# Second layer's edges: the index staging moves to the end of ScalarE's turn, and GpSimd waits for it alone

**Profile.** The page is one execution under the profiler, slowest core; times in us unless marked ns, Lnnn a source line. Parts: engine busy times, 40 slices in busy tenths (PEclk is TensorE's granted clock), DMA queues, the critical chain, the costliest instruction groups (busy, mean ns, idle before and its releaser), DMA issues. The chain is left out here.

```text
span 5700.6 us, 58915 instructions
## 1 busy us (share of the span) xinstructions
PE 2159.9 (38%) x11058; PEld 1171.7 (21%) x11198; DVE 3755.8 (66%) x6910; ACT 2772.9 (49%) x6222; POOL 3238.1 (57%) x2987
## 2 busy tenths in 40 slices
PE   2979999975000000000210000000055566665554
PEld 1445555533000000000110000000033333333332
DVE  5657777745687777777756787777755555555554
ACT  2768888843676667677321222222143333333332
POOL 5688888863665555555266666666314444444443
PEclk7999999988555555555565555555577777777777
DMA  9955656663465555566445555555412222222221
GB/s 320 321 97 105 109 105 108 109 130 95 140 240 211 203 201 214 203 220 233 162 153 164 184 189 189 184 194 182 144 38 74 73 73 71 64 70 65 72 73 60
DMA packets 305268, 832.36 MB, mean 146 GB/s; under 512 B 64550, under 2 KB 197174, under 8 KB 295811
## 3 DMA queue, kind: packets, MB, share of 16 engines
q1 hardware_dynamic: 123708, 565.99, 26.7%
q0 software_dynamic: 172208, 260.10, 20.7%
q10 hardware_dynamic: 9238, 5.24, 0.4%
HBM read 378.43 MB, written 452.66 MB: 146 GB/s over the span
## 5 line engine op out<-in xcount | busy, mean ns | idle before, releaser
L2542 POOL DMA_INDIRECT arena<-table,arena x622 | 593.0, 953 | 759.7 <-ACT arena L2569 577.8
L694 POOL DMA_INDIRECT tab<-arena x560 | 887.3, 1584 | 219.3 <-issue 131.2
L2624 PE MATMUL psum<-arena 128*128 (+2 forms) x4023 | 787.4, 350 | 541.6 <-issue 488.7
L1666 PE MATMUL psum<-ident,arena 128*128 128x128 f32 x15 | 3.7, 428 | 2580.6 <-DVEq L1694 2580.6
L2039 POOL DMA_INDIRECT arena<-table,arena x784 | 751.8, 959 | 372.5 <-issue 240.5
L835 PE MATMUL psum<-arena 128*128 128x512 bf16 (+1 forms) x4592 | 933.8, 353 | 6.2
L1415 POOL DMA_INDIRECT arena<-table,arena x588 | 580.5, 987 | 442.4 <-issue 197.4
L2624 PEld LDWEIGHTS psum<-arena 128*128 (+1 forms) x4050 | 412.7, 102 | 912.9 <-issue 676.3
L1666 PEld LDWEIGHTS psum<-ident,arena 128*128 128x128 f32 x15 | 2.7, 213 | 2581.3 <-DVEq L1694 2581.0
L835 PEld LDWEIGHTS psum<-arena 128*128 128x128 bf16 x4704 | 431.0, 98 | 466.5 <-issue 12.1
L1477 ACT ACTIVATE arena<-arena 128x128 f32<-128x128 f32 x1344 | 424.5, 389 | 210.3 <-issue 171.3
(11 more groups left out here) (425 smaller groups left out, 5521.5 us busy)
## 6 DMA issues: line engine op xcount, KB each, us to landing
rows<-arena SPq DMA_DIRECT2D x56, 3808.0 KB
arena<-seg_rows SPq DMA_DIRECT2D x112, 896.0 KB
rows<-arena SPq DMA_DIRECT2D x56, 1008.0 KB
rows<-arena SPq DMA_DIRECT2D x56, 896.0 KB
seg_rows<-arena SPq DMA_DIRECT2D x40, 896.0 KB
arena<-table,arena POOLq DMA_INDIRECT x1994
arena<-src_lanes SPq DMA_DIRECT2D x56, 448.0 KB
seg_rows<-arena SPq DMA_DIRECT2D x8, 1792.0 KB
```

Of the source, the lines that this page charges most:

```text
L694: eng.indirect_dma_start(out=m.tabs[j], out_offset=bass.IndirectOffsetOnAxis(ap=idx[g][:, k:k + 1], axis=0), in_=rows[g][:, k, 0:D], in_of ...
L2542: eng.indirect_dma_start(out=feat[h][:, j, :], out_offset=None, in_=m.table3, in_offset=bass.IndirectOffsetOnAxis(ap=idx[h][:, j:j + 1], a ...
L2624: t = eng.matmul(found[:, c:c + w], part[:, bass.ds(g * (TOGETHER * D) + n * D, D)], hot_cols[:, bass.ds(g * (TOGETHER * BATCH) + n * BATC ...
```

**Starting point.**

| what | value |
|---|---|
| median of 3 runs | 5708.22 us (5698.92 to 5721.61) |
| profiled execution's own time | 5702.35 us |
| its span | 5700.6 us |
| busy in the span: VectorE, GpSimd, ScalarE, TensorE | 66%, 57%, 49%, 38% |
| the stage's gathers (L1415), first to last | 1399.3 to 2694.2 us |
| ScalarE's column products into SBUF (L1477), 1344 of them | 424.5 us busy, 210.3 us idle before them |

**Reference program.**

```python
for r in range(R):
    mask = (edge_type == r)[:, None]
    h = (x @ W[r]).reshape(N, H, D)
    e_src = jnp.einsum('ehd,hd->eh', h[src], attn_src[r])
    e_dst = jnp.einsum('ehd,hd->eh', h[dst], attn_dst[r])
    e = jax.nn.leaky_relu(e_src + e_dst, negative_slope=NEG_SLOPE)
    e_for_max = jnp.where(mask, e, -1e+30)
    e_max = jnp.maximum(jax.ops.segment_max(e_for_max, dst, num_segments=N), 0.0)
    e_exp = jnp.where(mask, jnp.exp(e - e_max[dst]), 0.0)
    e_sum = jax.ops.segment_sum(e_exp, dst, num_segments=N)
    alpha = e_exp / (e_sum[dst] + 1e-08)
    msg = alpha[:, :, None] * h[src]
    out_rel = jax.ops.segment_sum(msg, dst, num_segments=N)
    out = out + out_rel.reshape(N, H * D)
```

**Patch.** ScalarE's copy of a half's indices (`idx`, four halves ahead) goes from the head of `exponentials` to the end of a turn, behind all the column products of the half whose feature buffer the gather will fill. There ScalarE itself waits for its own products (`masked`) and for VectorE's three columns (`direct`), and no longer for the landing of the features. GpSimd drops its waits for `masked` and `direct` and waits for the staged indices alone.

```diff
@@ gpsimd
                     for k in range(RING):
                         hold(eng, staged[k], i + 1)
-
-                        hold(eng, masked, masked_before(i, k) - (RING - 1) * MASKED1)
-                        hold(eng, direct, DIRECT * (nth(i, k) + 1))
                         for j in range(HALF):
                             eng.indirect_dma_start(out=feat[k][:, j, :], out_offset=None, in_=m.table1,
@@ scalar, exponentials(i, k)
-                    hold(eng, landed[k], 16 * HALF * (i + 1))
-                    eng.activation(idx[k], m.src_rel[:, edges(i, RING + k)], ACT.Copy).then_inc(staged[k], 1)
-
                     hold(eng, scored, SCORES1 * nth(i, k) + SCORES1 + 1)
@@ scalar, turn(i, last)
                         stage_keeps(*half(i, k + 1))
+
+                        eng.wait_ge(masked, masked_before(i, k) + MASKED1)
+                        eng.wait_ge(direct, DIRECT * (RING + nth(i, k) + 1))
+                        eng.activation(idx[k], m.src_rel[:, edges(i, RING + k)], ACT.Copy).then_inc(staged[k], 1)
                         eng.wait_ge(rows_free, nth(i, k) + 1)
                         fill((k - 1) % RING)
```

**Predicted.** Neither gathers nor one engine's busy time was taken as the bound, but ScalarE's slow steps and waits on its exponentials; -28 + 22 = -6 us gave about 5700 us, range 5645 to 5755 us.

**Effect.** Change in run time: -1.6%.

The changed kernel took 5615.52 us (median of 8 runs, 5614.01 to 5627.63) against 5704.62 us before in the same comparison: a ratio of 0.9843, 95% interval 0.9826 to 0.9859. That is 89 us less, outside the predicted range of 5645 to 5755 us.

What follows compares the result with a forecast made beforehand.

Steps and rivals of the forecast that it cites:

- The staging off the path to the exponentials: Second layer's edge stage, ScalarE: index staging no longer delays the exponentials, 1.4 us in each of 20 slow halves, 28 us gained.
- ScalarE's new wait for VectorE's columns: End of ScalarE's turn: in-order wait for VectorE's three direct columns, 1.1 us in each of 20 slow halves, 22 us lost.
- GpSimd's dropped waits: GpSimd ahead of a half's gathers: dropping its waits frees nothing, since gathers are no limit and GpSimd itself waits.
- the slow halves as given: Edge stage: quick halves of about 18 us alternate with slow ones of about 29 us; 20 slow halves estimated.
- gathers starting 0.2 to 0.5 us later: GpSimd in the edge stage: its gathers start 0.2 to 0.5 us later, which its idle time covers.
- shifted gathers might shorten the slow stretches: Gathers against state stores: could lengthen or shorten slow stretches, tens of microseconds either way; only widened the range.

**Why the prediction was wrong.**

**The main cause, which the prediction did not have.** The change made the kernel 89 us faster (5704.62 to 5615.52 us, ratio 0.9843) because it broke up long stretches in which ScalarE, VectorE and SyncE step on a common grid of about 0.70 us. (A half is 14 columns of edges; 56 halves make the stage.) Before, 22 such stretches had the start of a half's gathers inside and took 494 us; after, 7 took 118 us. VectorE's work in the stage stayed at 970 us while the stage went from 1283.2 to 1189.4 us. Two runs show that it matters when the gathers start: when nothing but a wait for the landing of the last half's gathers was added to the kernel before, no such stretch was left and the ratio was 0.9856 (0.9801 to 0.9911); when nothing but a clear of 0.96 us was put ahead of each half's gathers, it was 0.9871 (0.9837 to 0.9904). Over the eight traces, of the halves whose gathers start over 3 us after GpSimd is through with the last, 0 of 147 are slow (9 or more ScalarE steps on the grid within 21 us); from 1.7 to 3 us, 8 of 139; under 1.7 us, 73 of 114. Why gathers that start early keep the engines on that step is not shown.

**How the change gets there.** In two ways, and the runs show both. Gathers start later behind the last thing they need (VectorE's columns, ScalarE's products, GpSimd's own last gather), 1.51 us instead of 0.70 us on average, because ScalarE stages the indices only after it has seen the direct columns. And ScalarE's own wait there helps by itself: put alone into the kernel before it gave 0.9906 (0.9877 to 0.9935). Of the halves with less than 1.7 us between gathers, those in the three kernels where ScalarE waits are slow in 15 of 47, those in the kernel before, with the staging alone moved, or with the delay on GpSimd, in 58 of 67. By what way ScalarE's pause ends a stretch is not shown.

**The staging off the path to the exponentials, priced at 28 us gained.** Wrong. With the staging alone moved the kernel took 5738.37 us against 5724.1 us (1.0024, 0.9999 to 1.0049). The step counted one ScalarE step of 1.4 us in each slow half as time saved. But such a stretch lasts as long as the gathers that start in it, with or without that step: 23 of them had a start of gathers inside with the staging moved, 22 without.

**ScalarE's new wait for VectorE's columns, priced at 22 us lost in slow halves and at nothing in quick ones.** Wrong in place, and in sign as a whole. The wait is there, 55.3 us in all after the change, and in the half looked at the 20 products behind it went in 5.93 us without a gap and VectorE did not wait for its weights. Its cost is in the quick halves: the state store behind it lands later, and VectorE, which needs it landed before the first step of a half's sums, stood 105.1 us instead of 49.9 us there. The shorter halves took 20.4 to 20.7 us at the median in the three kernels in which ScalarE waits and gathers need not land first, and 19.1 to 19.2 us in the three in which it does not wait; in the changed kernel that is about 1.35 us in each of 35 halves, some 47 us. Even so the wait added alone made the kernel 48 us faster (5676.51 against 5724.1 us), with long halves down from 20 to 12.

**GpSimd's dropped waits, said to free nothing.** Not contradicted: with both put back the changed kernel still stood at 0.9864 (0.9809 to 0.9920), against 0.9843 without them. A cost of up to 0.8% is not excluded.

**The step that failed.** The prediction took the slow halves as given, about 20 of them (20 of 55 intervals were 25 us or longer, so the count was right), and shifted single steps within them. It saw quick and slow halves alternate, and GpSimd stand idle in between, but did not ask what started a slow one. It said that gathers starting 0.2 to 0.5 us later are covered by GpSimd's idle time; they came 0.8 us later, and a delay of 0.96 us alone, with no other edit, gave 72 us (5647.53 to 5575.56 us), more than any term of the sum. Its sentence that shifted gathers might shorten the slow stretches named the right thing but sized it too small, with tens of microseconds to either side and a range that ended at 5645 us; 15 of the 20 long halves went, about 132 us, against some 47 us that the other halves became longer.

**What to carry to other kernels.**

When a loop's steps alternate between quick and slow with the same work, look for what starts a slow one before pricing anything inside it: here it was mostly a half's gathers issued within 1.7 us of the last half's (73 of 114 such halves were slow, 8 of 286 others). A wait or a delay on an engine that is off the critical path can then be a gain, and the cheap test is to add one: a single wait for the landing of the last gathers gave 1.4% here, and on top of the change 2.2% in all. Where the stores of the same loop share the DMA queues, fix their order against the gathers too: where a store was issued within 0.9 us of a half's last gather, that gather landed some 6 us late.

**What the runs showed of the hardware.**

ScalarE, VectorE and SyncE can all slow to a common step of about 0.70 us while their instructions' own times stay the same (0.40 us a product), and the profile books it as issue idle or lays it to a semaphore long set. The state store is not needed for it: such a stretch of 17.5 us shows at 1460.6 us of the trace before, ahead of the first store at 1501.2 us. Nor are DMA load or gathers alone enough: with gathers in single file on top of the change the DMA share was 0.64, against 0.58 before, and no long stretch was left. What the engines share there stays open; no run told it, nor by what way a start of gathers prolongs the stretch.

The Trainium skill's page "NOTIFIC — the notification-queue block", section "7.1 Overflow: three behaviours, one of which stalls the engine", says that the block which records events can, in one of its modes, hold back what feeds it while its ring is full; no run here can show whether that is the grid.

A half's last gather, usually landed some 2.5 us after its issue, took 8.4 us when the store of 3.8 MB was issued 0.11 us behind it, and about as long in all eight halves in which the two came within 0.9 us of each other. The Trainium skill's page "DMA: Bandwidth & Descriptors", section "Queues, rings and completion order", has each DMA engine take turns between its queues packet by packet; the late landing agrees with a gather that waits its turn between the store's packets, but the runs don't separate that from other causes.
